# Layer-0 attention: the gate's rows mixed by GpSimd and VectorE ahead of one matmul

### What is the reference?

```python
x_shift = jnp.roll(x, shift=1, axis=1)

def mix(m, W, bias):
    return (m * x + (1.0 - m) * x_shift) @ W.T + bias
g = mix(mg, Wg_w, Wg_b).reshape(b, n, H, HD)
r = mix(mr, Wr_w, Wr_b).reshape(b, n, H, HD)
k = mix(mk, Wk_w, Wk_b).reshape(b, n, H, HD)
v = mix(mv, Wv_w, Wv_b).reshape(b, n, H, HD)
kv = k * v
...
wkv = jnp.swapaxes(accs, 0, 1) + u * kv
rw = r * wkv
...
ln = (rw - mean) * jax.lax.rsqrt(var + EPS)
out = (jax.nn.sigmoid(g) * ln).reshape(b, n, d)
return out @ Wo_w.T + Wo_b
```

### Which lines change?

For the gate alone, `m * x + (1 - m) * x_shift` is now formed on the rows, as `x_shift + m * (x - x_shift)`: GpSimd subtracts, VectorE multiplies and adds, and one matmul with the plain weights follows. The other three projections keep their two matmuls. The gate's two scaled sets of weights are no longer made. `diff` is one buffer; `mix` has two. The diff, whole:

```diff
--- before.py
+++ after.py
@@ -24,6 +24,7 @@
 C_PIDX = C_BP + 1
 NCOL = C_PIDX + 1
 G_, R_, K_, V_ = 0, 1, 2, 3
+MIXED = (G_,)
 
 RW = P + 1
 NU = 6
@@ -204,6 +205,8 @@
         idx = [part(TB).bitcast(i32) for _ in range(2)]
         xnT = [lay(part(NSEQ * (SEQ + 1)), "p (b t) -> p b t", b=NSEQ) for _ in range(2)]
         th = [part(NT) for _ in range(2)]
+        mix = {m: [part(NT) for _ in range(2)] for m in MIXED}
+        diff = part(NT)
 
         cls = [part(NTILE) for _ in range(8)]
         clsi = [part(NTILE).bitcast(i32) for _ in range(2)]
@@ -296,6 +299,8 @@
         a_scat = [sem(f"a_scat{p}") for p in range(2)]
         a_xT = signal("a_xT")
         a_xnT = signal("a_xnT")
+        a_d = signal("a_d")
+        a_mix = signal("a_mix")
         a_proj = signal("a_proj", 4)
         a_v = signal("a_v")
         a_rw = signal("a_rw")
@@ -493,17 +498,28 @@
                 pool.wait_ge(a_se.sem, a_se.at(n, 1))
                 nc.gpsimd.tensor_tensor(s_all[:, tiles(n), :], s_all[:, tiles(n), :], bo_bc.unsqueeze(1).to_broadcast([P, TB, P]), ALU.add).then_inc(a_bo.sem, 1)
 
+            def differences(n, p, first=False):
+                pool.wait_ge(a_xnT.sem, a_xnT.at(n, 1))
+                if not first:
+                    pool.wait_ge(a_mix.sem, a_mix.at(n, 0))
+                nc.gpsimd.tensor_tensor(byseq(diff), xnT[p][:, :, 1:SEQ + 1], xnT[p][:, :, 0:SEQ], ALU.subtract).then_inc(a_d.sem, 1)
+
+            differences(0, 0, first=True)
             pool.wait_ge(route_ready, 1)
             pool.wait_ge(fill_done, 16 * (NTL // 9))
             scatter(0, 2)
+            differences(1, 1)
             scatter(1, 3)
             scatter(2, 0)
+            differences(2, 0)
             scatter(3, 1)
             with pool.Fori(0, (NB - 4) // 2) as r:
                 for p in (1, 0):
                     i = r * 2 + (2 - p)
+                    differences(i + 2, p)
                     scatter(i + 3, 1 - p)
                     add_bias(i - 1)
+            differences(NB - 1, 1)
             for n in range(NB - 4, NB):
                 add_bias(n)
 
@@ -827,6 +843,8 @@
                 v.tensor_scalar(hbg[:, :], col(C_BG), 0.5, None, ALU.mult)
                 link(v.tensor_scalar(omm[:, :], cols_sb[:, C_MIX:C_MIX + 4], -1.0, 1.0, ALU.mult, ALU.add))
                 for n in range(4):
+                    if n in MIXED:
+                        continue
                     v.tensor_scalar(wm[:, n, 0, :], w4_sb[:, n, :], col(C_MIX + n), None, ALU.mult)
                     r = v.tensor_scalar(wm[:, n, 1, :], w4_sb[:, n, :], omm[:, n:n + 1], None, ALU.mult)
                 r.then_inc(wm_ready, 1)
@@ -917,6 +935,13 @@
                 dve.wait_ge(a_proj.sem, a_proj.at(n, 3))
                 v.scalar_tensor_tensor(rw, banks[3][:, :], col(C_BR), wkv, ALU.add, ALU.mult).then_inc(a_rw.sem, 1)
 
+            def mix0(n, p):
+
+                dve.wait_ge(a_d.sem, a_d.at(n, 1))
+                for m in MIXED:
+                    last = v.scalar_tensor_tensor(byseq(mix[m][p]), byseq(diff), col(C_MIX + m), xnT[p][:, :, 0:SEQ], ALU.mult, ALU.add)
+                last.then_inc(a_mix.sem, 1)
+
             def block0(i, p, before, first=False, left=3):
                 dve.wait_ge(a_sq.sem, a_sq.at(i, 1))
                 v.tensor_reduce(vs, sq.rearrange("p (h d) -> p h d", d=HD), X, ALU.add).then_inc(a_vs.sem, 1)
@@ -932,11 +957,16 @@
                 dve.wait_ge(a_oTp.sem, a_oTp.at(i, 1))
                 dve.wait_ge(a_th.sem, a_th.at(i, 1))
                 v.scalar_tensor_tensor(oT, th[p], 1.0, banks[7][:, :], ALU.add, ALU.mult).then_inc(a_oT.sem, 1)
+                if left >= 2:
+                    dve.wait_ge(a_proj.sem, a_proj.at(i, 4))
+                    mix0(i + 2, p)
 
             routing()
+            mix0(0, 0)
             kv0(0)
             wkv0(0)
             rows0(2, 0, None)
+            mix0(1, 1)
             block0(0, 0, None, first=True)
             with dve.Fori(0, (NB - 4) // 2) as r:
                 own.enter(r, 2 * 5)
@@ -1280,8 +1310,12 @@
                     dst = banks[b][:, :].rearrange("p (b t) -> p b t", b=NSEQ)
                     if m == G_ and not first:
                         pe.wait_ge(a_th.sem, a_th.at(n, 0))
-                    mm(dst, wm[:, m, 0, :], xnT[p][:, :, 1:SEQ + 1], start=True, stop=False)
-                    mm(dst, wm[:, m, 1, :], xnT[p][:, :, 0:SEQ], start=False, stop=True).then_inc(a_proj.sem, 1)
+                    if m in MIXED:
+                        pe.wait_ge(a_mix.sem, a_mix.at(n, 1))
+                        mm(dst, w4_sb[:, m, :], byseq(mix[m][p]), start=True, stop=True).then_inc(a_proj.sem, 1)
+                    else:
+                        mm(dst, wm[:, m, 0, :], xnT[p][:, :, 1:SEQ + 1], start=True, stop=False)
+                        mm(dst, wm[:, m, 1, :], xnT[p][:, :, 0:SEQ], start=False, stop=True).then_inc(a_proj.sem, 1)
 
             def out_w0(n):
                 pe.wait_ge(a_oT.sem, a_oT.at(n, 1))
```

### What did one profiled run look like?

One profiled execution on the slowest core, in us unless ns is written; L12 is line 12 of the kernel. 1 busy time (PEld: TensorE's weight loads), 2 busy tenths in 40 slices (PEclk: granted clock), 3 DMA queues, 4 the chain that ended last, 5 costly groups with the idle time before them and its releaser, 6 DMA issues.

```text
span 1135.4 us, 21484 instructions
## 1 busy us (share of the span) xinstructions
PE 897.6 (79%) x6453; PEld 780.8 (69%) x6454; DVE 802.7 (71%) x1507; ACT 493.2 (43%) x1428; POOL 584.1 (51%) x393
## 2 busy tenths in 40 slices
PE   0759999799999999917638844999999999999620
PEld 0335555599999999916617733888888888888520
DVE  6737777566666666659579953777778887778856
ACT  1325666444443443426502212555556655665121
POOL 0155554122222222233007874778888787778845
PEclk9879999899999999965568986999999999999865
DMA  9997000011111111160003112444555545552613
GB/s 254 232 214 124 28 28 21 15 32 36 37 35 35 33 32 34 31 150 1 1 0 99 43 46 74 111 136 128 139 146 140 144 132 140 139 133 58 148 37 111
DMA packets 117863, 98.65 MB, mean 87 GB/s; under 512 B 11993, under 2 KB 111205, under 8 KB 117792
## 3 DMA queue, kind: packets, MB, share of 16 engines
q1 hardware_dynamic: 108480, 80.84, 30.0%
q0 software_dynamic: 9312, 16.94, 4.8%
HBM read 65.76 MB, written 34.26 MB: 88 GB/s over the span
## 4 chain that ended last, share of the span: by engine, by line
PE 53%; issue 12%; DVE 11%; POOL 10%; DMA 6%; ACT 3%; SPq 3%; POOLq 0%; DVEq 0%; ACTq 0%
PE bank L1329 11%; PE bank L1340 11%; POOL xs L549 6%; PE bank L1450 5%; PE bank L1283 4%; PE bank L1284 4%; DMA gs<-work 3%; DVE bank L1040 3%; PE bank L1263 3%; DMA xs<-work 2%; PE bank L1382 2%; PE bank L1390 2%; PE bank L1376 2%; PE bank L1258 2%; SPq L417 2%
## 5 line engine op out<-in xcount | busy, mean ns | idle before, releaser
L531 POOL TENSOR_TENSOR work<-work 128x2048 f32<-128x2048 f32 x52 | 212.0, 4077 | 65.5 <-ACT work L722 46.4
L514 POOL DMA_INDIRECT gs<-work x72 | 71.1, 988 | 200.2 <-DVE work L963 196.0
L1450 PEld LDWEIGHTS bank<-ident,work 128*128 128x128 f32 x1024 | 116.7, 143 | 55.7 <-issue 37.9
L1450 PE MATMUL bank<-ident,work 128*128 128x128 f32 x1024 | 125.6, 277 | 32.0 <-DVE work L1072 23.1
L1033 DVE TENSOR_TENSOR work<-bank,work 128x2048 f32<-128x2048 f32 x64 | 145.9, 2280 | 0.2 <-ACT work L728 0.2
L1329 PE MATMUL bank<-work 128*128 128x128 f32 x1152 | 141.8, 277 | 0.0
L1340 PE MATMUL bank<-wts,work 128*128 x1152 | 140.2, 275 | 0.0
L1329 PEld LDWEIGHTS bank<-work 128*128 128x128 f32 x1152 | 136.0, 194 | 0.0
L1340 PEld LDWEIGHTS bank<-wts,work 128*128 128x128 f32 x1152 | 134.2, 192 | 0.0
L554 POOL DMA_INDIRECT gs<-work x91 | 91.0, 1000 | 21.0 <-issue 19.5
L549 POOL DMA_INDIRECT xs<-wts,pos_i x64 | 77.4, 1210 | 37.4 <-issue 19.2
(11 more groups left out here) (216 smaller groups left out, 1886.3 us busy)
## 6 DMA issues: line engine op xcount, KB each, us to landing
work<-in_wl SPq DMA_DIRECT2D x182, 193.5 KB, 2.7
wts<-gs SPq DMA_DIRECT2D x16, 512.0 KB, 7.2
xs<-work SPq DMA_DIRECT2D x13, 458.5 KB, 12.8
work<-xs SPq DMA_DIRECT2D x91, 65.5 KB, 2.5
xs<-work SPq DMA_DIRECT2D x8, 580.5 KB, 12.9
work<-xs SPq DMA_DIRECT2D x72, 64.5 KB
x_all<-in_x SPq DMA_DIRECT2D x8, 512.0 KB, 7.2
out<-x_all SPq DMA_DIRECT2D x8, 512.0 KB, 3.2
```

The costliest lines, as they stand in the source:

```text
L531: nc.gpsimd.tensor_tensor(av[g % 2].rearrange("p (g h d) -> p g h d", g=H, h=H), a_b, v_b, ALU.mult).then_inc(b_avp.sem, 1)
L1450: last = mm(banks[heads_bank(i)][:, t * P:(t + 1) * P], av[n % 2][:, g * P:(g + 1) * P], ident[:, :], is_transpose=True, start=(g == 0), s ...
```

### What were the times without the change?

| | |
|---|---|
| time, median of 3 runs | 1137.35 us (1135.33 to 1138.12) |
| profiled execution | 1137.22 us, span 1135.4 us |
| TensorE (PE) busy over the span | 897.6 us, 79% |
| VectorE (DVE) busy over the span | 802.7 us, 71% |
| GpSimd (POOL) busy over the span | 584.1 us, 51% |
| from 140 to 180 us, busy of 40 us: PE, DVE, ACT, POOL | 40.00, 31.69, 24.84, 22.16 us |
| granted clock of PE from 60 to 100 us, and from 140 to 180 us | 0.79, 1.00 of full speed |
| share of the DMA engines from 60 to 100 us, and from 140 to 180 us | 1.22, 0.09 |
| GpSimd's bias addition (L494, 128x512), mean of one | 1285 ns |

### What did the forecast say?

TensorE's matmuls bound the kernel at 9.53 us a block; after the change a second loop would, at 9.3 us. 1137.35 - 2.6 (some 13 blocks) + 0.5 (start) = 1135.2 us, range 1131 to 1140.

### Did it help?

The edit hardly moved the run time (+0.29%).

The changed kernel takes 1138.64 us in the median of 18 runs (1136.39 to 1142.25), the kernel before, run beside it, 1135.79 us (1132.76 to 1138.26). The ratio is 1.0029, with a 95% interval of 1.002 to 1.0039: slower by 0.3%. The two profiled executions have spans of 1134.6 us (after) and 1135.4 us (before); the one of after is the fastest of its 18 runs, so the spans are not compared, only the stage that was changed.

The account below looks back on a forecast made before the run.

Parts of the forecast that it names:

- TensorE gives up the chain: Blocks between about 82 and 218 us: one 0.86 us step less for the gate; TensorE alone would need 8.67 us a block.
- a second loop: From one centering matmul to the next, through TensorE's projections and VectorE's scans: nothing shrinks, 9.3 us a block.
- the gain of 2.6 us: About 0.2 us less in each of some 13 blocks, 2.6 us in all.
- VectorE's mix costs 0.75 us: In each block: costs 0.75 us, as L916 does, and fits into 1.27 us of idle time before L922.
- GpSimd's subtraction runs in GpSimd's own idle time: In each block: takes about the 1285 ns of GpSimd's bias addition, in its own idle time.
- The start costs 0.5 us: One subtraction before GpSimd's scatters, which release a 10.16 us DMA wait: 0.5 us counted, as DMA engines are saturated.
- The strongest way to slower: Subtraction slows VectorE 0.5 us a block, start takes 1.3 us: about 1142 us; slower by over 0.3% got 0.19.
- the start's 1.3 us: The whole subtraction before GpSimd's first scatters, counted in full only in the slower case of about 1142 us.

### Why was the prediction wrong?

It forecast 1135.2 us, 2.15 us less than the kernel before, most likely within 0.3%; the kernel became 0.3% slower (1.0029, interval 1.002 to 1.0039). That the time still lies inside the forecast range of 1131 to 1140 us, and the change inside the 0.3%, is luck: a block was to shrink by about 0.2 us and grew by 0.41 us.

The main cause: in nine blocks in a row GpSimd's new subtraction starts 0.01 us ahead of VectorE's small copy of the scatter positions, and the copy waits until the subtraction is over. It takes 1.07 us instead of 0.16, on the loop that sets the period, and a block takes 9.94 us instead of 9.53. Eight blocks at 0.41 us are 3.3 us; the attention, from its third centering matmul to its last output matmul, takes 3.19 us more (135.10 against 131.91). With the subtraction kept and VectorE's mix left out the kernel still lost as much (1.0033, 9.95 us a block). With the mix kept and the subtraction left out it was faster than before (0.9982, 9.37 us a block). With both kept, and VectorE's two small copies in a form that does not wait, a block took 9.30 us; the time of that kernel, 0.9987 of the one before (0.9971 to 1.0003), is not clear of noise. With both kept, and GpSimd's bias additions moved to the next stage, a block took 9.33 us and the kernel was faster than before (0.9974, 0.9956 to 0.9991).

That it becomes 0.41 us a block and not 0.91 has two parts that can be read off: without the wait the loop would be 9.28 us, as in the last blocks of both kernels, where nothing is copied; and VectorE's idle time before the keys' step (where it takes the keys from their projection), about 0.25 us, takes up part of it: 9.28 + 0.91 - 0.25 = 9.94.

The Trainium skill, "SBUF — State Buffer", section "Who interferes with whom", says that VectorE's copies can use the pair of SBUF ports that it shares with GpSimd, and that whichever starts first keeps the pair for its whole instruction while the other blocks. The trace agrees: 1.07 us for the copy, ending 0.04 us after the subtraction. The page also says that a reduction never contends on trn2; the copy made by a reduction took 0.15 us beside the subtraction.

Why the two meet can be seen from two lines of the kernel before:

```profile
151.35 1.28 POOL L494 TENSOR_TENSOR s_all<-s_all,rows_sb 128x512 f32 x1
...
153.59 0.16 DVE L897 COPY work<-pos_i 128x4 int32 x1
```

The bias addition ended at about 152.6 us (151.35 + 1.28); another 1.05 us of GpSimd work from there reaches 153.7 us, across the start of VectorE's copy of the positions at 153.59 us. This drawing alone would give a wait of only 0.1 us. In the changed kernel GpSimd comes later: one of its scatters begins 0.23 us behind VectorE's scans and takes 1.23 us instead of 0.96, ending 1.46 us after the scans began. From the start of the scans it is then 5.39 to 5.42 us to the subtraction and 5.41 to 5.42 us to the copy, in nine blocks in a row. It does not drift out of the way either: the scatters wait for the normalised rows and so for the copy, and the next subtraction waits behind the scatters. With VectorE's mix left out, the copy took only 0.37 us in an early block, where the scatter began 0.04 us behind the scans and was not longer, and 1.07 to 1.09 us in all blocks after it. That the scans hold the scatter back, and so keep the two engines in step, is read from these times; no run took it away.

Point by point:

- *TensorE gives up the chain, and a second loop through the values' and keys' projections and VectorE keeps the period at 9.3 us.* Right. With the wait removed in three different ways, blocks took 9.30, 9.33 and 9.37 us; the gain of 2.6 us is what the stage shows when the bias additions are moved away (129.16 instead of 131.91 us, 2.75 us less).
- *VectorE's mix costs 0.75 us and fits into its idle time.* Right: 0.75 us, with 0.62 us of idle time left.
- *GpSimd's subtraction runs in GpSimd's own idle time.* This is the step that failed. It was priced as an addition to a free engine (1.05 us, where some 1.28 us was expected), what it does to VectorE was put at nothing in the sum, and it was not placed in time. Drawn in time, as above, it meets VectorE's copy.
- *The start costs 0.5 us.* It cost nothing: the scatter's DMA wait became 9.27 instead of 10.16 us, and the third centering matmul starts at 82.36 us in both kernels.
- *The strongest way to slower: the subtraction slows VectorE by 0.5 us a block.* This was the mechanism; it was named, but kept out of the sum. Its figure of 1142 us lies 4.65 us above the kernel before, and the kernel lost 2.85 us: the start's 1.3 us did not come, and a block grew by 0.41 us in eight blocks where 9.3 + 0.5 - 9.53 = 0.27 us in some 13 blocks was counted.

### What carries over to other kernels?

Work moved to GpSimd is not free because GpSimd is idle: draw when it will start, and look which VectorE instructions stand there. Copies inside SBUF, and VectorE instructions with two SBUF inputs, waited for GpSimd's additions and subtractions here; reductions, and instructions with one PSUM input, did not. Where a tiny instruction suddenly takes as long as another engine's instruction beside it, compare their ends: equal ends in every block point to a wait, and changing the place or the form of either shows which.

Before counting what a shorter engine gives, look for the next loop: of the 0.86 us that TensorE gave up in a block, 0.25 us was all that could come.

### What was not expected of the hardware?

The wait also reaches VectorE instructions that are not copies: with 14 bias additions in a row on GpSimd (19.34 us) two scans took 3.08 us instead of 1.27. The same section of the Trainium skill states this for instructions with two SBUF inputs, and the trace agrees.

GpSimd's side gets longer too. Issuing one scatter took as a rule 0.96 us in the kernel before; where a scan of VectorE had begun just ahead of it, it took 1.23 us in the changed kernel (scan at 149.48 us, issue at 149.71 us) and 1.34 us with the copies made by reductions. In all seven traces, from 79 us on, each scatter that began 0.10 to 0.34 us behind the scans ended 1.45 to 1.48 us after the scans' start, while those that began up to 0.04 us behind them, or ahead, took 0.95 to 0.99 us. So the scan looks like the reason, but no run changed it to test that.
